# Transposed adjacency laid out by partition and spread by GpSimd into a block-diagonal tile

## What was changed

The host lays the transposed adjacency out as (g m) q t n, so that each partition's data for all quads lies together. It is loaded in eight transfers of four quads each into a compact tile `adjc`, which lies in a part of `big` that the products reach late. GpSimd copies each quad's two blocks from there into `aT`; its columns for the other graph stay zero. The copies of products that overwrite `adjc` wait for the blocks read from it. The router's table and the batch norm's gamma and beta are laid out by partition too. The loops of TensorE and SyncE in this stage are unrolled whole, and the last eight steps of ScalarE's and VectorE's are.

```diff
--- before.py
+++ after.py
@@ -98,7 +98,7 @@
     x_q = x.rearrange("(q t g) n d -> q (g n) t d", t=2, g=2)
     out_q = out.rearrange("(q t g) n d -> q t (g n) d", t=2, g=2)
     adj_q = adj.rearrange("(q t g) n m -> q (g n) t m", t=2, g=2)
-    adjT_pairs = adjT.rearrange("(q t g) m n -> q g m t n", t=4, g=2)
+    adjT_rows = adjT.rearrange("g m q t n -> (g m) q t n")
 
 
     z_dram = nc.dram_tensor("z_scratch", [B + SLOTS, N, D], F32, kind="Internal").ap()
@@ -157,6 +157,9 @@
 
             x_in = [big[:, (NQ - RING1 + m) * 4 * YG:(NQ - RING1 + m + 1) * 4 * YG].rearrange("p (t d) -> p t d", t=2)
                     for m in range(RING1)]
+            adjc_at = NQ - 2 * RING1
+            adjc = big[:, adjc_at * 4 * YG:(NQ - RING1) * 4 * YG].rearrange("p (q t n) -> p q t n", q=NQ, t=2)
+            CHUNK = NQ // 8
             z_sums = sb(st, "z_sums", [P, E, D])
             raw = z_sums[:, 0:2, :]
             zs = sb(st, "zs", [P, RINGZ, D])
@@ -211,7 +214,8 @@
             w_low = sem("w_low")
             small_loaded = sem("small_loaded")
             x_loaded = [sem(f"x_loaded{m}") for m in range(RING1)]
-            aT_loaded = [sem(f"aT_loaded{m}") for m in range(RING1 // 2)]
+            adj_chunk = [sem(f"adj_chunk{k}") for k in range(8)]
+            aT_set = sem("aT_set")
             aT_ready = sem("aT_ready")
             consts1 = sem("consts1")
             ids = sem("ids")
@@ -257,6 +261,8 @@
             def keep_y(eng, op, q, t):
 
                 eng.wait_ge(y_done, q.value(2, t + 1))
+                if q.i is None and adjc_at <= q.k < NQ - RING1:
+                    eng.wait_ge(aT_set, 2 * min(8 * (q.k - adjc_at + 1), NQ))
                 src = psY[2 * q.slot(2) + t]
                 op(xsum[:, :, ds(q.value(4, 2 * t), 2)], src[:, :, P:P + 2]).then_inc(y_kept[t], 1)
                 op(graph_cols(q, t), src[:, :, 0:P].rearrange("p c (g n) -> p c g n", g=2)).then_inc(y_kept[t], 1)
@@ -303,13 +309,10 @@
                         p = q.slot(RING1)
                         sp.dma_start(x_in[p], x_q[ds(q.value(1), 1)].rearrange("a p t d -> (a p) t d")).then_inc(x_loaded[p], 16)
 
-                    def load_adj(q):
-
-                        p = q.slot(RING1)
-                        for g in range(2):
-                            sp.dma_start(aT[g * N:(g + 1) * N, p:p + 2, :, g * N:(g + 1) * N].rearrange("m q t n -> m (q t) n"),
-                                         adjT_pairs[ds(q.half().value(1), 1), g].rearrange("a m t n -> (a m) t n")
-                                         ).then_inc(aT_loaded[p // 2], 16)
+                    def load_adj(k):
+
+                        quads = slice(k * CHUNK, (k + 1) * CHUNK)
+                        sp.dma_start(adjc[:, quads], adjT_rows[:, quads]).then_inc(adj_chunk[k], 16)
 
                     def load_weights(n):
                         if not n.before(2):
@@ -319,25 +322,24 @@
 
                     for q in range(RING1):
                         load_x(Number(q))
-                        if q == 0:
-                            sp.wait_ge(aT_ready, 1)
-                        if q % 2 == 0:
-                            load_adj(Number(q))
+                        if q < 2:
+                            load_adj(q)
                         if 0 < q < 3:
                             load_weights(Number(q - 1))
-                    sp.dma_start(rw[:], router_w.rearrange("(c p) e -> p c e", p=P)).then_inc(small_loaded, 16)
+                    sp.dma_start(rw[:], router_w).then_inc(small_loaded, 16)
                     sp.dma_start(rb[:], router_b.rearrange("(a e) -> a e", a=1).to_broadcast([B, E])).then_inc(small_loaded, 16)
-                    sp.dma_start(gT[:], gammaT.rearrange("(c p) e -> p c e", p=P)).then_inc(small_loaded, 16)
-                    sp.dma_start(bT[:], betaT.rearrange("(c p) e -> p c e", p=P)).then_inc(small_loaded, 16)
+                    sp.dma_start(gT[:], gammaT).then_inc(small_loaded, 16)
+                    sp.dma_start(bT[:], betaT).then_inc(small_loaded, 16)
 
                     def step(q):
                         sp.wait_ge(y_done, q.value(2, 2))
                         load_x(q + RING1)
                         if q.slot(2) == 1:
-                            load_adj(q + (RING1 - 1))
                             load_weights(q.half() + 2)
-
-                    steps(sp, step, 0, 0, NQ - RING1, NQ - RING1 - 1, RING1)
+                        if q.slot(4) == 2 and q.k // 4 + 2 < 8:
+                            load_adj(q.k // 4 + 2)
+
+                    steps(sp, step, 0, NQ - RING1, NQ - RING1, NQ - RING1 - 1, RING1)
                     for n in range(PIECES, NW):
                         load_weights(Number(n))
 
@@ -376,6 +378,22 @@
                     nc.gpsimd.affine_select(out=before, in_=before, compare_op=ALU.is_ge, fill=1.0,
                                             base=0, pattern=[[1, B]], channel_multiplier=-1).then_inc(ids, 1)
                     nc.gpsimd.memset(minus_half[:], -0.5).then_inc(ids, 1)
+
+                    def expand(q):
+
+                        pool.wait_ge(adj_chunk[q // CHUNK], 16)
+                        if q >= RING1:
+                            pool.wait_ge(y_done, 2 * (q - RING1) + 2)
+                        for g in range(2):
+                            rows = slice(g * N, (g + 1) * N)
+                            if q or g:
+                                pool.wait_ge(aT_set, 2 * q + g)
+                            nc.gpsimd.tensor_copy(aT[rows, q % RING1, :, rows], adjc[rows, q, :, :]).then_inc(aT_set, 1)
+
+                    pool.wait_ge(ids, 7)
+                    pool.wait_ge(aT_ready, 1)
+                    for q in range(NQ):
+                        expand(q)
                     pool.wait_ge(w_low, NW)
                     nc.gpsimd.memset(z_sums[:], 0.0).then_inc(z_sums_zeroed, 1)
                     pool.wait_ge(sorted_, 4)
@@ -413,7 +431,7 @@
                         act.wait_ge(w_loaded[n.slot(2)], n.turn(2, 16, 16))
                         act_copy(row(wh_c, n.value(1)), raw[:, n.slot(2), :]).then_inc(w_high, 1)
 
-                    steps(act, with_pieces(keep, high_part), 0, 0, NQ, NQ - 1, 4)
+                    steps(act, with_pieces(keep, high_part), 0, 0, NQ - 2 * RING1, NQ - 1, 4)
                     for n in range(PIECES, NW):
                         high_part(Number(n))
 
@@ -487,7 +505,7 @@
                                                 ALU.subtract).then_inc(w_low, 1)
 
                     keep = with_pieces(lambda q: keep_y(dve, nc.vector.tensor_copy, q, 1), expert_low_part)
-                    steps(dve, keep, 0, 0, NQ, NQ - 1, 4)
+                    steps(dve, keep, 0, 0, NQ - 2 * RING1, NQ - 1, 4)
                     for n in range(PIECES, NW):
                         expert_low_part(Number(n))
 
@@ -616,7 +634,7 @@
 
                         p = q.slot(RING1)
                         pe.wait_ge(x_loaded[p], q.turn(RING1, 16, 16))
-                        pe.wait_ge(aT_loaded[p // 2], q.turn(RING1, 32, 32))
+                        pe.wait_ge(aT_set, q.value(2, 2))
                         for t in range(2):
                             if not q.before(2):
                                 pe.wait_ge(y_kept[t], q.value(2, -2))
@@ -627,7 +645,7 @@
                             ins.then_inc(y_done, 1)
 
                     pe.wait_ge(aT_ready, 1)
-                    steps(pe, y_products, 0, RING1, NQ, NQ - 1, RING1)
+                    steps(pe, y_products, 0, NQ, NQ, NQ - 1, RING1)
 
 
                     for t in range(2):
@@ -1273,9 +1291,15 @@
     import concourse.bacc as bacc
     from concourse.bass_utils import run_bass_kernel_spmd
 
+    N, NQ = x.shape[1], x.shape[0] // 4
+
+    def by_partition(a):
+        return a.reshape(-1, P, a.shape[1]).transpose(1, 0, 2)
+
     laid_out = dict(
-        x=x, adj=adj, adjT=np.swapaxes(adj, 1, 2), router_w=L0_gnn_router_w, router_b=L0_gnn_router_b,
-        expert_w=L0_gnn_expert_w, gammaT=np.swapaxes(L0_gnn_bn_gamma, 0, 1), betaT=np.swapaxes(L0_gnn_bn_beta, 0, 1),
+        x=x, adj=adj, adjT=np.swapaxes(adj, 1, 2).reshape(NQ, 2, 2, N, N).transpose(2, 3, 0, 1, 4),
+        router_w=by_partition(L0_gnn_router_w), router_b=L0_gnn_router_b,
+        expert_w=L0_gnn_expert_w, gammaT=by_partition(L0_gnn_bn_gamma.T), betaT=by_partition(L0_gnn_bn_beta.T),
         wqT=np.swapaxes(L1_gnn_Wq, 0, 1), wkT=np.swapaxes(L1_gnn_Wk, 0, 1),
         wvT=np.swapaxes(L1_gnn_Wv, 0, 1), woT=np.swapaxes(L1_gnn_Wo, 0, 1),
     )
```

## What the kernel has to compute

```python
def L0(x, adj, router_w, router_b, expert_w, bn_gamma, bn_beta):
    scores = x.mean(axis=1) @ router_w + router_b
    top1 = jnp.argmax(scores, axis=-1)
    support = jnp.einsum('bnh,bhk->bnk', x, expert_w[top1])
    out = jnp.einsum('bnm,bmk->bnk', adj, support)
    # batch norm with sums over each expert's graphs, gamma and beta, relu
def L1(x, adj, Wq, Wk, Wv, Wo):      # 16 heads
    a = einsum('bhnd,bhmd->bhnm', q, k) * D ** -0.5 + 2 * adj
    # softmax, product with v, output projection Wo
x = layernorm(x + L0(x, adj, ...))   # x: (128, 64, 512), adj: (128, 64, 64), float32
x = layernorm(x + L1(x, adj, ...))
```

## Where the time went without the edit

| what | value |
|---|---|
| time, median of 3 runs | 1377.93 us (1376.31 to 1379.83) |
| the profiled execution | 1376.53 us, span 1374.4 us |
| TensorE busy over the span | 1297.8 us (94%) |
| VectorE, ScalarE, GpSimd busy | 935.2, 696.0, 654.1 us |
| first stage: last product ends in the chain of waits | 90.62 us |
| x loads in the first 95 us, 512 KB each, median from issue to landing | 5.1 us |
| from 20 to 80 us: TensorE busy in each 20 us | 15.61, 15.10, 15.26 us |
| from 20 to 80 us: DMA busy share, GB/s | 0.88 to 0.97, 262 to 281 |

### Profiler output for the unedited kernel

The page is one execution under the profiler, slowest core; times in us unless marked ns, Lnnn a source line. Parts: engine busy times, 40 slices in busy tenths (PEclk is TensorE's granted clock), DMA queues, the critical chain, the costliest instruction groups (busy, mean ns, idle before and its releaser), DMA issues.

```text
span 1374.4 us, 30941 instructions
## 1 busy us (share of the span) xinstructions
PE 1297.8 (94%) x9862; PEld 1092.0 (79%) x9863; DVE 935.2 (68%) x1679; ACT 696.0 (51%) x1519; POOL 654.1 (48%) x496
## 2 busy tenths in 40 slices
PE   6769999965999999999999999999999999999995
PEld 6757888855888888888888888888888888888884
DVE  3454555544677777777777777777777777777766
ACT  3435666653644544455555555444444555545551
POOL 0003444464555555555555555555555555555511
PEclk9989999987999999999999999999999999999998
DMA  8943444461211111111111121111111111112100
GB/s 255 288 130 77 88 89 92 92 192 64 64 49 49 51 49 49 49 49 49 49 49 49 56 72 64 49 49 51 49 49 49 49 49 49 49 49 64 49 18 31
DMA packets 69525, 98.31 MB, mean 72 GB/s; under 512 B 24128, under 2 KB 24128, under 8 KB 69440
## 3 DMA queue, kind: packets, MB, share of 16 engines
q1 hardware_dynamic: 69440, 97.04, 23.8%
HBM read 62.94 MB, written 34.08 MB: 71 GB/s over the span
## 4 chain that ended last, share of the span: by engine, by line
PE 88%; SPq 4%; DMA 3%; DVE 2%; issue 2%; POOL 1%; ACT 0%; POOLq 0%; ACTq 0%; DVEq 0%
PE ps L1147 54%; PE ps L670 12%; PE ps L1176 9%; PE ps L1214 5%; PE ps L1199 4%; PE ps L624 2%; PE ps L1160 2%; DMA zs<-in_adjT 2%; SPq L353 1%; SPq L349 1%; SPq L310 1%; DMA z_scratch<-zs 1%; SPq L304 0%; POOL big L807 0%; DMA big<-in_x 0%
## 5 line engine op out<-in xcount | busy, mean ns | idle before, releaser
L867 POOL TENSOR_TENSOR big<-big 64x512 f32<-64x512 f32 x248 | 360.3, 1453 | 129.2 <-issue 88.7
L943 ACT ACTIVATE big<-big 128x1024 f32<-128x1024 f32 x64 | 67.8, 1060 | 267.9 <-POOL big L853 267.9
L925 ACT ACTIVATE big<-ps 32x256 f32<-32x256 f32 x512 | 191.0, 373 | 7.2 <-PE ps L1147 1.0
L872 POOL TENSOR_TENSOR big<-big,minus_half 128x1 f32<-128x1 f32 x64 | 36.6, 573 | 289.3 <-DVE big L1091 289.3
L1147 PE MATMUL ps<-xTh,w_h 128*128 128x256 f32 x1024 | 172.2, 290 | 2.1 <-DVE xTl L1022 1.9
L1147 PE MATMUL ps<-xTl,w_h 128*128 128x256 f32 x1024 | 162.9, 281 | 0.0
L1147 PE MATMUL ps<-xTh,w_l 128*128 128x256 f32 x1024 | 162.5, 280 | 0.0
L1147 PEld LDWEIGHTS ps<-xTh,w_h 128*128 128x128 f32 x1024 | 138.8, 189 | 18.5 <-issue 11.5
L1147 PEld LDWEIGHTS ps<-xTl,w_h 128*128 128x128 f32 x1024 | 139.3, 189 | 0.0
L1147 PEld LDWEIGHTS ps<-xTh,w_l 128*128 128x128 f32 x1024 | 139.1, 188 | 0.0
L392 POOL TENSOR_TENSOR z_sums<-z_sums,zs 128x512 f32 x66 | 85.4, 1294 | 112.5 <-ACT zs L265 112.5
(11 more groups left out here) (148 smaller groups left out, 2548.5 us busy)
## 6 DMA issues: line engine op xcount, KB each, us to landing
big<-in_x SPq DMA_DIRECT2D x64, 512.0 KB, 5.2
z_scratch<-zs SPq DMA_DIRECT2D x132, 128.0 KB, 2.2
big<-z_scratch SPq DMA_DIRECT2D x32, 512.0 KB, 4.1
out<-big SPq DMA_DIRECT2D x64, 256.0 KB, 4.7
z_sums<-in_expert_w SPq DMA_DIRECT2D x16, 256.0 KB, 4.6
zs<-in_adjT SPq DMA_DIRECT2D x32, 64.0 KB, 4.3
big<-in_adj SPq DMA_DIRECT2D x32, 64.0 KB, 1.9
big<-in_wqT SPq DMA_DIRECT2D x1, 1024.0 KB, 5.5
```

The costliest lines, as they stand in the source:

```text
L867: nc.gpsimd.tensor_tensor(zt, zt, tab[rows, k, ds(e[g], 1), :].rearrange("p a d -> p (a d)"), op).then_inc(bn_applied, 1)
L925: ins = nc.scalar.activation(kz[b.slot(2)][rows, c_, :, j * N:(j + 1) * N], ring(RING_K[c_])[rows, 0:2 * P].rearrange("p (g n) -> p g n", ...
```

## A guess before measuring

The prediction took transfers to bound the first stage, with queue work falling from 80 to about 66 us and the stage ending 12 to 16 us earlier. Taking 14 us off 1377.9 gave 1364 us, range 1357 to 1372.

## Measured

Run time went down by 1.0%.

The changed kernel takes 1363.49 us (median of 4 runs, 1361.56 to 1364.89) where the kernel before takes 1377.12 us (4 runs): the ratio is 0.9896, 95% interval 0.9879 to 0.9912, so 13.6 us less at the medians.

The account below looks back on a forecast made before the run.

Parts of the forecast that it names:

- its new time of 2.2 us a quad: First stage: with queue and TensorE both near 66 us and four x buffers, a quad should take about 2.2 us.
- transfers bound this stage: First stage, to about 90.6 us: transfers take about 2.6 us a quad, where TensorE needs 2.05 us.
- 17 us of queue time: First stage: the adjacency's 8192 small packets cost 17 us; the same bytes as 1024 packets of 2 KB, 5.6 us.
- The price of a small packet: DMA queues, first stage and a later stretch: about 33 ns a small packet, 88 ns a large one, as an estimate.
- the 11200 packets under 512 bytes: First stage's transfers: small packets, claimed to be nearly all 256-byte adjacency rows, beside about 10240 of 2 KB.
- the total of the queue's work: First stage: queue work was to fall from 80 us to about 66 us.
- the 11 us of the forecast: First 95 us: 2 KB packets cut queue work by about 11 us in the kernel before; 256-byte ones restore about 78 us.
- The small tables: First stage's loads: three tables go from 1536 tiny packets to 384, about 2 us less queue work.
- GpSimd's copy: First stage: 64 spreading copies of 64x128, 0.4 us each, about 1 us a quad with hand-offs, off the path.
- The first product: Start of the first stage: GpSimd's spreading was to add about 0.5 us to the path at the first quad.
- the forecast's four x buffers: First stage: only four x buffers cover a 5.1 us landing, so a quad should take about 2.2 us.
- The path by which GpSimd would bind the stage: First stage: copies cost 2.9 us a quad, 93 us in all; it ends about 10 us later, 1388 us; slower 0.05.

## Looking back

### Why the prediction had the time and not the cause

**The sum.** Forecast were 1364 us, 12 to 16 us off the first stage and later stages untouched. Measured were 1363.5 us and 15.3 us off that stage. But the forecast laid the gain to the wrong thing, and that the number came out is in part luck: its new time of 2.2 us a quad rests on TensorE's own 2.05 us and a little for x, which any cure of the wait for the adjacency would reach, whatever had caused that wait.

**The step that failed: "transfers bound this stage", by the queue's work.** The forecast read TensorE's 23.9 us of waiting for the adjacency as a sign of a full queue, and put 17 us of queue time on 8192 packets of 256 bytes. Putting those packets back into the changed kernel, with the same eight loads at the same points, left it at 1363.48 us; the stage ended 1.6 us later and the queue's work rose by 3.1 us. Giving the kernel before 2 KB packets, laid over its buffers without regard to the blocks, cut the queue's work by 6.8 us, but it saved 3.6 us of the kernel (interval 1 to 6 us) and left 22.3 us of the wait.

**The main cause is the lead.** Before, the adjacency went straight into the block-diagonal tile's four buffers, a pair of quads at a time, and a pair's buffer was free only when its products were done. So the load had to be issued and had to land while TensorE worked on the other pair. The kernel before: TensorE's wait for it (us, times, longest), the median from issue to landing of these loads and of the second layer's, and the timeline of one turn (SPq rows are the issues):

```profile
PE ps L624 <- DMA zs<-in_adjT: 23.9, 13, 5.5
```

```profile
zs<-in_adjT SPq DMA_DIRECT2D x32, 64.0 KB, 4.3
big<-in_adj SPq DMA_DIRECT2D x32, 64.0 KB, 1.9
```

```profile
44.07 1.42 SPq L310 DMA_DIRECT2D zs<-in_adjT  x2
...
45.01 3.84 PE L624 MATMUL ps<-zs,big 128*128 128x130 f32 x32 [1.70 <-DMA zs<-in_adjT]
...
50.62 3.84 PE L624 MATMUL ps<-zs,big 128*128 128x130 f32 x32 [1.78 <-DMA zs<-in_adjT]
```

Two issues take 1.4 us and a landing 4.3 us at the median, 5.7 us together, against 3.84 us of work: 1.9 us short. Behind its start TensorE waited 12 times, 18.4 us in all, 1.5 us each. The compact tile lifts that: nothing has to be free for the adjacency to arrive, so from the third on each load is issued with five quads of work to cover it, and only GpSimd's short copies, 0.65 us for a quad, wait for a buffer. A pair of runs shows it, both of the changed kernel with 32 loads of 64 KB at the same places: issued with two quads of work to cover them the kernel took 1391.2 us, issued with six 1368.5 us. The stage differs by 25.6 us. Of that 5.2 us are a wait at its end that comes only with late loads into the compact tile; 12.9 us are TensorE's other waits, and 7.5 us longer products at a lower granted clock (0.89 late, 1.00 early). The rest of the change does not do it alone: the late-load run has the compact tile, the spreading, packets of 1 KB and the unrolled loops, and is slower than the kernel before. Nor does the smaller number of loads make the stage shorter: with 32 early loads it ends at 75.65 us, with eight at 75.32. Unrolled loops in the kernel before were not run by themselves.

The Trainium skill, "SBUF — State Buffer", section "The DMA setup-cost knee", says that a transfer pays about 2 us whatever its size. This case's trace is close to it where the queue is quiet: the second layer's 64 KB loads of the adjacency land 1.9 us after issue.

In the first stage the same 64 KB take 4.3 us, in a queue that is 0.88 to 0.97 busy. Packets of 2 KB made that 4.1 us in the kernel before: they shorten the landing little, and lead covers it.

**The price of a small packet was too high.** Two stretches with different shares of small packets were solved for 33 and 88 ns a packet. Between the changed kernel with large and with small packets, 0.033 x 95 x 16 = 50 us of engine time separate 8192 small packets from 1024 large ones; with 88 ns for the large, a small one comes to (50 + 90) / 8192 = 17 ns. The kernel before with and without 2 KB packets gives 0.072 x 95 x 16 = 109 us and (109 + 90) / 8192 = 24 ns in the same way. The forecast also took nearly all of the 11200 packets under 512 bytes for adjacency rows; 8192 are, 73%. And the busy share depends on more than the packets: with the same 8192 small ones it was 83.9% with 32 late loads in the kernel before and 73.9% with eight early ones. So the total of the queue's work came out as forecast, 67 us against 66, by luck: of the 13 us that it fell, the packets make 3 to 7 us, and the rest was not forecast.

The Trainium skill, "DMA: Bandwidth & Descriptors", section "Why small descriptors are slow (HBM only)", counts 11 cycles for a 256-byte descriptor on this chip, 3 of them overhead (27%). As an estimate from that page, 3/8 on top of the 5.6 us of queue time that the forecast gave the same bytes in large packets is 2.1 us. The runs show more than that, 3.1 us in the changed kernel with its early loads and 6.8 us in the kernel before with its late ones, and both less than the 11 us of the forecast.

**The small tables** were given 2 us; with their old layout the changed kernel took 1361.96 us, its queue share moved by 0.2 points, 0.2 us, and the stage ended at 75.25 us against 75.32. That term is near zero.

**What held.** GpSimd's copy was put at 0.4 us and took 0.315 us; 64 of them, 20.1 us, stay off the path. The first product was to start 0.5 us later and starts 0.8 us later, at 6.33 instead of 5.50 us. A quad was to take about 2.2 us; 69.0 us from the first product to the last are 2.16 us, and TensorE's 6.1 us of waits among them are for x, as the forecast's four x buffers had it. The path by which GpSimd would bind the stage did not open.

### What to carry to other kernels

When an engine waits for the last load in a busy queue, ask first what the load itself had to wait for: compare the work that covers it with issue plus landing, before counting packets. A buffer in the final layout that is refilled in place ties the load to the consumer; a compact landing tile with a cheap copy by an idle engine unties them, even if every load then lands later, as here (6.2 us for 256 KB, 4.3 us for 64 KB before). To tell lead from queue work, keep the loads and their places and change only which data each one brings.

### What was not expected of the hardware

GpSimd's copies slowed when VectorE subtracted two tiles of SBUF at the same moment. GpSimd's and VectorE's timelines of the kernel after, around 30 us:

```profile
29.51 0.65 POOL L391 COPY zs<-big 64x128 f32<-64x128 f32 x2 [3.12 <-DMA big<-in_adjT]
30.31 1.18 POOL L391 COPY zs<-big 64x128 f32<-64x128 f32 x2 [0.16 <-PE ps L642]
```

```profile
30.31 0.68 DVE L504 TENSOR_TENSOR w_l<-z_sums,w_h 128x512 f32 x1
```

The pair that began with the subtraction took 1.18 us instead of 0.65, while VectorE kept its 0.68 us. Three more pairs ran into a subtraction, and took 1.09, 1.01 and 0.76 us; the other pairs behind the first quads took 0.64 or 0.65 us. The Trainium skill, "GPSIMD Engine Reference", section "Key points", says that GpSimd shares its SBUF interfaces with VectorE and contends with VectorE's instructions that have two SBUF inputs; the trace agrees, with 0.1 to 0.5 us for these four pairs.

The other thing was that packets cost little where lead is there: the same 2.1 MB of adjacency as 8192 packets of 256 bytes added 3.1 us of queue work and 1.6 us to the stage. In the kernel before, with its late loads, the step to 2 KB packets took away 6.8 us of queue work and 3.3 us of the stage.
